# A depthwise convolution with weights made from the pooled input: the last batch in another form from its first tile on, poolings reordered, and loads in pairs

**Trace summary.** How to read it: one execution, slowest core, us unless ns; L and a number is a source line. 1 busy time by engine, 2 the same in 40 slices (tenths; PEclk the granted TensorE clock), 3 DMA queues, 4 the chain that set the end, 5 groups by cost and what they waited for, 6 DMA issues and landing times.

```text
span 1270.9 us, 8078 instructions
## 1 busy us (share of the span) xinstructions
PE 1002.0 (79%) x2562; PEld 456.3 (36%) x2562; DVE 934.1 (74%) x795; ACT 821.9 (65%) x817; POOL 193.4 (15%) x86
## 2 busy tenths in 40 slices
PE   0003998896789899889599899988948989988885
PEld 0003543442333544334243354344423435333331
DVE  0000887795777888888487888888848787999997
ACT  6878598632676659843366658883256674777774
POOL 0000000000000000000000000000000000899998
PEclk9999999999899899999799989999979998999998
DMA  8999899999999999999999999999999995699996
GB/s 355 422 423 425 351 425 427 427 426 426 427 426 427 407 385 428 426 426 427 426 426 426 428 373 426 426 427 427 426 426 426 426 417 235 275 424 426 423 426 286
DMA packets 71630, 517.61 MB, mean 407 GB/s; under 512 B 8642, under 2 KB 9538, under 8 KB 9636
## 3 DMA queue, kind: packets, MB, share of 16 engines
q1 hardware_dynamic: 43940, 315.76, 59.8%
q10 hardware_dynamic: 27648, 201.34, 37.6%
HBM read 315.74 MB, written 201.33 MB: 407 GB/s over the span
## 4 chain that ended last, share of the span: by engine, by line
DMA 59%; DVE 21%; ACT 10%; issue 5%; PE 3%; SPq 1%; POOLq 0%; DVEq 0%; ACTq 0%
DMA slots<-x_dram 31%; DMA out_dram<-outs 28%; DVE outs L634 7%; ACT outs L431 6%; DVE tile_ps L634 4%; ACT slots L398 3%; PE tile_ps L497 3%; DVE outs L637 3%; DVE slots L637 2%; DVE outs L658 2%; DVE tile_ps L666 2%; DVE sums L630 1%; ACT outs L430 1%; POOLq L163 0%; DVE outs L673 0%
## 5 line engine op out<-in xcount | busy, mean ns | idle before, releaser
L497 PE MATMUL tile_ps<-slots,mats 128*128 128x510 f32 (+3 forms) x2154 | 943.0, 592 | 124.3 <-DVE outs L658 104.6
L634 DVE SCALAR_TENSOR_TENSOR outs<-slots,taps,outs 128x1020 f32<-128x1020 f32 (+1 forms) x444 | 569.1, 1282 | 185.7 <-ACT outs L431 174.9
L497 PEld LDWEIGHTS tile_ps<-slots,mats 128*128 128x128 f32 x2154 | 406.6, 193 | 651.6 <-issue 644.9
L398 ACT ACTIVATE slots<-slots 128x2048 f32<-128x2048 f32 x183 | 347.7, 1900 | 104.0 <-DMA slots<-x_dram 104.0
L431 ACT ACTIVATE outs<-slots,bias_sb,taps 128x2040 f32<-128x2040 f32 x148 | 306.7, 2072 | 0.0
L430 ACT ACTIVATE outs<-bias_sb 128x8 f32<-128x8 f32 x148 | 31.4, 212 | 272.0 <-DMA out_dram<-outs 220.7
L658 DVE TENSOR_TENSOR outs<-outs,tile_ps 128x1024 f32<-128x1024 f32 x148 | 179.7, 1214 | 4.2 <-PE tile_ps L497 4.0
L370 POOL TENSOR_SCALAR_AFFINE_SELECT mats<-taps 128x128 f32<-128x128 f32 x34 | 16.6, 510 | 1047.8 <-PE tile_ps L497 543.3
L497 PE MATMUL tile_ps<-w_sb 128*48 128x144 f32 x164 | 26.9, 321 | 121.0 <-ACT slots L398 116.4
L382 POOL TENSOR_TENSOR outs<-outs,slots 128x1792 f32<-128x1792 f32 x23 | 92.1, 4005 | 21.3 <-DVE outs L637 20.8
L449 ACT ACTIVATE slots<-slots,bias_sb,taps 128x2040 f32<-128x2040 f32 x44 | 91.4, 2076 | 0.0
(11 more groups left out here) (35 smaller groups left out, 75.2 us busy)
## 6 DMA issues: line engine op xcount, KB each, us to landing
slots<-x_dram SPq DMA_DIRECT2D x284, 1024.0 KB, 18.7
out_dram<-outs ACTq DMA_DIRECT2D x171, 1024.0 KB, 9.1
out_dram<-slots ACTq DMA_DIRECT2D x21, 1024.0 KB, 9.9
slots<-x_dram SPq DMA_DIRECT2D x8, 2048.0 KB, 27.4
halo<-x_dram SPq DMA_DIRECT2D x12, 64.0 KB, 16.1
w_sb<-w_dram SPq DMA_DIRECT2D x2, 144.0 KB
w_sb<-w_dram SPq DMA_DIRECT2D x1, 72.0 KB
w_sb<-b_dram SPq DMA_DIRECT2D x2, 3.0 KB
```

Of the source, the lines that this page charges most:

```text
L398: act.activation(x_t, x_t, ACT.Copy, accum_out=to).then_inc(pooled, 1)
L497: return nc.tensor.matmul(out_ap, lhsT, rhs, start=start, stop=stop)
L634: return V.scalar_tensor_tensor(o, xr, tap(n, k), o, ALU.mult, ALU.add)
```

**Starting point.**

| what | before |
|---|---|
| median of 3 runs | 1269.81 us (1269.38 to 1272.62) |
| profiled execution, its own time | 1272.58 us |
| its span | 1270.9 us |
| busy: PE, DVE, ACT, POOL | 1002.0, 934.1, 821.9, 193.4 us |
| moved by DMA | 517.61 MB, mean 407 GB/s over the span |
| chain that ended last | DMA 59%, DVE 21%, ACT 10%, issue 5%, PE 3% |
| loads of 1 MB | 284, median 18.7 us from issue to landing |
| loads of 2 MB | 8, median 27.4 us |
| stores of 1 MB | 171 from the output buffers (9.1 us), 21 from places of x (9.9 us) |

**Reference program.**

```python
b, c, h, w = x.shape                                   # 4, 192, 256, 256, float32
pooled = x.mean(axis=(2, 3))
t = pooled @ w1.T                                      # 192 -> 48
t = gamma * (t - running_mean) * rsqrt(running_var + EPS) + beta
t = relu(t)
wt = (t @ w2.T + b2).reshape(b * DIM, 1, 3, 3) * MASK  # 4 of the 9 taps are kept: three above, one left
out = conv_general_dilated(x.reshape(1, b * c, h, w), wt, (1, 1), padding 1, feature_group_count=b * DIM)
out = out + bias                                       # one value for each channel
```

**Change tried.** The GpSimd form now begins with the first tile of the last batch; its output and scratch buffers take other places, and no tile of the last batch is loaded again before that batch's fourth tile is done (before, three were loaded at the end of the third batch). The places are shifted by one, so that pairs of tiles lie side by side, and in the first three batches most loads bring two tiles at once; a pair waits until both places are free. At the beginning the order of loads is another. At a change DVE sums two leading tiles (second batch) or one (later ones) in place of three, and ACT sums the others after it has started the second tile. The network's results lie in other parts of PSUM, so the second tile's matmuls wait for all taps, and the taps of the second and third groups are computed after the first tile is done. Blank lines are left out of the diff.

```diff
--- before.py
+++ after.py
@@ -36,91 +36,98 @@
 S = 24
 LEAD = 3
 KEEP = S - LEAD
 OTHERS = TPB - KEEP
 PASS = 6
+EARLY = 15
 OUT = 3
 BUSY = TPB - LEAD
 MIXED = 8
+LATEST = 2
 BANK = 512
-LAST = 4
-ZS = 3
+FIRST_L = NT - TPB
+ZS = LEAD
 XO = 3
-DEAD = ZS + XO
 GR = 7
-FIRST_L = NT - TPB + LAST
-LIVE = S - DEAD
+LIVE = S - ZS - XO
 HI = 64
 KH = GPB * TAPS // 2
 PARTS = ((0, TAPS), (TAPS, KH), (KH, GPB * TAPS))
-assert TPB % S == 0 and (OTHERS - LEAD) % PASS == 0 and PASS == 2 * LEAD
+assert TPB % S == 0 and (OTHERS - LEAD) % PASS == 0 and PASS == 2 * LEAD and LEAD + EARLY + LATEST < KEEP
+def place(b, i):
+    if b == B - 1 and i >= KEEP:
+        return 1 + XO + (i - KEEP) % LIVE
+    return (i + 1) % S
 def ring(m):
-    return (KEEP + (m if m < LEAD else (m - LEAD) % PASS)) % S
-def order(pb, kind, m):
-    return pb * (TPB - LEAD) + (m if kind == "pass" else OTHERS + m)
+    k = m if m < LEAD else (m - LEAD) % PASS
+    return place(0, KEEP + k)
 def late_turn(j):
-    return NT - TPB + DEAD + (j - LEAD) * 7 // 5
-def place(b, i):
-    return S - LIVE + (i - S) % LIVE if b == B - 1 and i >= S else i % S
+    return FIRST_L + XO + j * 7 // 5
 def steps():
     before, at = [], [[] for _ in range(NT)]
-    before += [("pass", 0, m) for m in range(OTHERS)] + [("keep", 0, r) for r in range(KEEP)]
+    before += [("pass", 0, m) for m in range(LEAD)] + [("keep", 0, LEAD + r) for r in range(EARLY)]
+    before += [("pass", 0, m) for m in range(LEAD, OTHERS)]
+    before += [("keep", 0, r) for r in range(KEEP) if not LEAD <= r < LEAD + EARLY]
     before += [("pass", 1, m) for m in range(LEAD)]
-    for b in range(B):
-        if b < B - 1:
-            todo = [("pass", b + 1, m) for m in range(LEAD, OTHERS)]
-            todo += [("again", b, j) for j in range(OTHERS - MIXED)]
-            late = [("again", b, j) for j in range(OTHERS - MIXED, OTHERS)]
-            for r in range(KEEP):
-                todo.append(("keep", b + 1, r))
-                if r % 2:
-                    todo += late[r // 2:r // 2 + 1]
-            for i in range(BUSY):
-                at[b * TPB + i] += todo[len(todo) * i // BUSY:len(todo) * (i + 1) // BUSY]
-            nxt = [("pass", b + 2, m) if b + 2 < B else ("again", b + 1, m) for m in range(LEAD)]
+    for b in range(B - 1):
+        todo = [("pass", b + 1, m) for m in range(LEAD, OTHERS)]
+        todo += [("again", b, j) for j in range(OTHERS - MIXED)]
+        late = [("again", b, j) for j in range(OTHERS - MIXED, OTHERS)]
+        for r in range(KEEP):
+            todo.append(("keep", b + 1, r))
+            todo += {3: late[0:2], 7: late[2:4], 11: late[4:6], 15: late[6:7], 17: late[7:8]}.get(r, [])
+        for i in range(BUSY):
+            at[b * TPB + i] += todo[len(todo) * i // BUSY:len(todo) * (i + 1) // BUSY]
+        if b + 2 < B:
             for k in range(LEAD):
-                at[b * TPB + BUSY + k].append(nxt[k])
-        else:
-            for j in range(LEAD, OTHERS):
-                at[late_turn(j)].append(("again", b, j))
+                at[b * TPB + BUSY + k].append(("pass", b + 2, k))
+    for j in range(OTHERS):
+        at[late_turn(j)].append(("again", B - 1, j))
     return before, at
 BEFORE, LOADS = steps()
 LAG = 2
 LATE = 3
-LATEST = 2
 def slot_of(load):
     kind, b, m = load
-    return ring(m) if kind == "pass" else m if kind == "keep" else place(b, KEEP + m)
+    return ring(m) if kind == "pass" else place(b, m if kind == "keep" else KEEP + m)
 def pair_of(load):
     kind, b, m = load
-    return ("keep", 0, m - m % 2) if kind == "keep" and b == 0 and LEAD < m < KEEP - 1 else load
+    i = m if kind == "keep" else KEEP + m
+    if kind == "pass":
+        two = m >= LEAD
+    elif kind == "keep":
+        two = i < TPG if b else LEAD < i < LEAD + EARLY
+    else:
+        two = b < B - 1 and S <= i < 2 * S - 2
+    return (kind, b, m - 1) if two and i % 2 else load
 def counts():
@@ -138,12 +145,19 @@
 LANDS = counts()
+def by_dve(load):
+    kind, b, m = load
+    return kind == "pass" and b and m < (2 if b == 1 else 1)
 def pools():
     at = [[] for _ in range(NT + LAG)]
+    at[0] += [x for x in BEFORE[TPB:] if not by_dve(x)]
     for n, loads in enumerate(LOADS):
         for x in loads:
             kind, b, m = x
-            if kind == "pass" and m >= LEAD:
+            if kind == "pass" and not by_dve(x):
                 at[n + LAG if n % TPB < BUSY else n // TPB * TPB + TPB].append(x)
             elif kind == "keep":
@@ -153,6 +167,9 @@
 POOLS = pools()
+ORDER = {x: k for k, x in enumerate(BEFORE[:TPB] + [x for at in POOLS for x in at])}
+LEADS = {x: k for k, x in enumerate(x for b in range(1, B) for x in [("pass", b, m) for m in range(LEAD)] if by_dve(x))}
 def conv_kernel(nc, x, w1, gamma, beta, mean, var, w2, b2, bias, out):
@@ -186,10 +203,11 @@
         tile_ps = [ctx.enter_context(nc.psum_tensor(f"tile_ps{i}", [P, FREE], F32)) for i in range(2)]
         conv_ps = [ps[:, 0:AF] for ps in tile_ps]
-        hid_ps = tile_ps[0][:, AF:AF + BANK]
-        taps_ps = [tile_ps[0][:, AF + BANK:], tile_ps[1][:, AF:AF + BANK], tile_ps[1][:, AF + BANK:]]
+        hid_ps = conv_ps[0][:, 0:BANK]
+        taps_ps = [conv_ps[0][:, BANK:], conv_ps[1][:, 0:BANK], conv_ps[1][:, BANK:]]
         landed = [sem(f"landed{i}") for i in range(S)]
         stored = [sem(f"stored{i}") for i in range(OUT + XO)]
@@ -221,9 +239,6 @@
...
         def out_place(n):
             if n < FIRST_L:
                 return n % OUT
-            k = (n - FIRST_L) % (OUT + XO)
-            return (FIRST_L + k) % OUT if k < OUT else k
+            return (n - FIRST_L) % (OUT + XO)
         def out_buf(n):
             k = out_place(n)
-            return outs[:, k * FREE:(k + 1) * FREE] if k < OUT else slot(ZS + k - OUT)
+            return outs[:, k * FREE:(k + 1) * FREE] if k < OUT else slot(place(B - 1, k - OUT))
         def stores_of(k, n):
             return 16 * sum(out_place(m) == k for m in range(n))
         def z_buf(n):
-            return slot((n - FIRST_L) % ZS)
+            return slot(place(0, KEEP + (n - FIRST_L) % ZS))
         def tap(n, k):
             b, g = n // TPB, n % TPB // TPG
@@ -274,46 +288,53 @@
                 if below:
                     sp.wait_ge(edge_done, m + 2)
-            def load(what):
+            def pooled_by_all(what):
+                if what in LEADS:
+                    sp.wait_ge(lead_pooled, LEADS[what] + 1)
+                else:
+                    sp.wait_ge(pooled, ORDER[what] + 1)
+            def wait_place(what):
                 kind, b, m = what
-                s, _ = LANDS[what]
                 if kind == "pass":
                     if m < LEAD:
                         if b == 1:
-                            sp.wait_ge(pooled, order(0, "pass", OTHERS - PASS + m) + 1)
+                            pooled_by_all(("pass", 0, OTHERS - PASS + m))
                         elif b > 1:
                             freed((b - 1) * TPB - LEAD + m)
                     elif m < 2 * LEAD:
-                        if b:
-                            sp.wait_ge(lead_pooled, LEAD * (b - 1) + m - LEAD + 1)
-                        else:
-                            sp.wait_ge(pooled, order(b, "pass", m - LEAD) + 1)
+                        pooled_by_all(("pass", b, m - LEAD))
                     elif m < 3 * LEAD:
                         if b:
                             freed((b - 1) * TPB + m - 2 * LEAD)
                     else:
-                        sp.wait_ge(pooled, order(b, "pass", m - PASS) + 1)
-                    i = KEEP + m
+                        pooled_by_all(("pass", b, m - PASS))
                 elif kind == "keep":
                     if b:
                         freed((b - 1) * TPB + S + m)
                     elif m < LEAD:
-                        sp.wait_ge(pooled, order(0, "pass", OTHERS - LEAD + m) + 1)
-                    i = m
-                else:
-                    i = KEEP + m
-                    if m < PASS and b < B - 1:
-                        sp.wait_ge(pooled, order(b + 1, "pass", OTHERS - PASS + m) + 1)
-                    elif b == B - 1 and i >= S:
+                        pooled_by_all(("pass", 0, OTHERS - LEAD + m))
+                else:
+                    if b == B - 1:
                         freed(late_turn(m))
+                    elif m < PASS:
+                        pooled_by_all(("pass", b + 1, OTHERS - PASS + m))
                     else:
-                        freed(b * TPB + i - S)
-                if pair_of(("keep", b, m + 1)) == what:
-                    src = x_g[b * GPB + i // TPG][:, i % TPG * FREE:(i % TPG + 2) * FREE]
-                    sp.dma_start(slots[:, s * FREE:(s + 2) * FREE], src).then_inc(landed[s], 16)
-                else:
-                    sp.dma_start(slot(s), x_dram(b, i)).then_inc(landed[s], 16)
+                        freed(b * TPB + KEEP + m - S)
+            def load(what):
+                kind, b, m = what
```

(88 more changed lines are left out.)

**After the run.** New time over old: 1.0248, so slower.

The changed kernel takes 1302.06 us (median of 4, 1301.33 to 1304.79) against 1271.21 us before in the same measurement: a ratio of 1.0248, with a 95% interval of 1.0229 to 1.0267. It is slower by 31 us, where about 6 us faster was forecast.

What follows compares the result with a forecast made beforehand. Transfers were taken to set the pace until the last batch, and DVE's chain after the last change. About -4 us in the last batch and -1 us at each of two changes gave 1264 us, between 1256 and 1273.

Steps and rivals of the forecast that it cites:

- Loads by pairs move the same bytes, so they gain nothing there by themselves: Until the last batch, where transfers set the pace: loading by pairs gains nothing, at best keeping the queue full.
- the worst case, at 1278 us: Between 130 and 1040 us: pairs hold back loads behind them, the queue runs dry, about 1278 us; slower had chance 0.15.
- busy transfers as the test: From 690 to 910 us: transfers busy throughout at 419 GB/s, so they set the pace, with DVE busy 186 of 220 us.
- the last batch, -4 us: Last batch: four tiles at 4.16 us save 5.1, tap wait costs 2, moved loads save perhaps 1; about -4 us.
- The wait for the taps: Last batch: the second tile's matmuls wait for the first tile and all taps, an estimated cost of 2 us.
- the three loads moved out of the third batch: Three loads move from the third batch's busy end into the holes after the last change, saving perhaps 1 us.
- -1 us at each of two changes: Poolings moved to ACT end the first tile 3 to 4 us earlier; the second gives most back: -1 us per change.

**Why the prediction was wrong.**

**The main cause.** Loads by pairs cost 37 us: the changed kernel took 1302.1 us, and with loads of one tile 1265.1 us, all else of the change kept (and seven pairs at the start); before it was 1271.2. Taken away one after the other, the pairs' cost falls into three parts of like size. With each pair loaded by two transfers, in packets of 8 KB in place of 16, at the same waits, the kernel took 1290.1 us: 12 us. With each tile also counted as landed when it is in itself, 1275.1: 15 us. With each tile also waiting for its own place alone, 1265.1: 10 us. Another order of removal could share them otherwise; that wasn't tried.

**Wrong: "Loads by pairs move the same bytes, so they gain nothing there by themselves", and so the sum charged nothing for them.** This is the step that failed: the term put at nothing measured 37 us. That a pair might start late was named as the worst case, at 1278 us; late issue was real but only 10 of 37 us. Two mechanisms were missing:

- *Joint landing.* The first tile of a pair can't be summed or used until the second is in, and its place comes free later. In a ring of places this holds up the loads behind it. Counting tiles singly gave 15 us back, and the dips in GB/s between the changes of batch went with it. The traces show the queue of loads run thinner: between 475 and 730 us, 5.8 MB of loads were issued and not yet landed on average without pairs, 5.6 with the common wait alone, and 5.1 with joint landing too.
- *Packets.* A pair goes in packets of 16 KB (611 ns), a store in packets of 8 KB (309 ns). As an estimate, if an engine takes a packet of each queue in turn (a packet of the profile for each turn), the eight packets that each of 16 engines moves of a store take 8 x (309 + 611) ns = 7.4 us in place of 8 x (309 + 309) = 4.9; measured landing went from 9.1 to 11.1 us, and back to 9.1 with packets of 8 KB. Only three output buffers serve the first three batches, so ACT's wait for a free one rose from 220.7 to 325.3 us. The counterpart, single loads left at 8 KB and each store split into two with packets of 4 KB, made that wait 355.9 us (197.0 with whole stores) and the time 1309 us with no late pair, in one run; twice the number of stores may have a part in that. That the engines alternate by packet is inferred from these numbers; the profile's records don't tell the engines apart. The Trainium skill, "DMA: Bandwidth & Descriptors", section "Queues, rings and completion order", states it: each engine goes round the queues it has work for, packet by packet. The landing times here agree: 2.0 us longer, by the estimate 8 x (611 - 309) ns = 2.4.

**Wrong in what it looked for: busy transfers as the test.** The prediction took the transfers for busy up to the last batch and asked only whether a late pair would let the queue run dry. From 690 to 910 us the transfers' share was 1.00 before and after, at 419 and 408 GB/s, so the share did not show the loss.

**Right in sum: the last batch, -4 us.** In the kernel without pairs it took 208.7 us with its change, before 212.7. The four tiles after the first took 17.8 us in place of 21.8: one step of 5.3 us, then 4.2 each. The wait for the taps cost about 1.2 us, not the 2 estimated; the three loads moved out of the third batch, counted at 1 us, brought nothing there that shows (the third batch with its change took 307.2 us, before 307.3). The two misses cancel.

**Wrong: -1 us at each of two changes.** The prediction let the first tile after a change end 3 to 4 us earlier and the second tile give most of that back. In the kernel without pairs, the first tile came 1.5 and 3.4 us earlier (12.5 and 10.9 us after the last tile, before 14.0 and 14.3), but the second came 2.9 and 2.1 us later (21.9 and 21.3 us, before 19.0 and 19.2): the wait for the taps took back more than all of it. The taps of the second and third groups now stand behind the poolings on ACT, PE waits for these taps, and DVE for PE. At the change to the third batch (ACT, PE, DVE, in the kernel without pairs):

```profile
749.66 1.91 ACT L415 ACTIVATE slots<-slots 128x2048 f32<-128x2048 f32 x1 [1.39 <-DMA slots<-x_dram]
...
751.57 0.22 ACT L436 ACTIVATE taps<-tile_ps 128x2 f32<-128x2 f32 x2
...
751.93 10.50 PE L514 MATMUL tile_ps<-slots,mats 128*128 128x512 f32 x20 [1.92 <-ACT taps L436]
...
759.04 1.22 DVE L679 TENSOR_TENSOR outs<-outs,tile_ps 128x1024 f32<-128x1024 f32 x1 [5.38 <-PE tile_ps L514]
```

Neither gain nor loss reached the end: at the 41st tile of these two batches both kernels stood level (264.9 and 264.7 us after the last tile of the preceding batch, before 264.8 and 265.1), and a batch with its change took 307.5 and 307.2 us, before 306.9 and 307.3.

**Not forecast:** 4 us gained up to the end of the first batch (431.4, before 435.4), with the new order of loads there; which part of the change does this wasn't tested. So it is partly luck that the kernel without pairs, at 1265.1 us, lies near the 1264 forecast: the last batch gave its 4 us, the changes gave nothing, and the start gave what no term of the sum held.

**To carry to other kernels.**

Joining loads changes three things besides their number: when the load may start, when its first half may be used, and how the transfer engines share their time between queues with packets of different size. This kernel's transfers already ran at 426 GB/s with loads of 1 MB, and joining them won nothing and lost on all three. Look at GB/s by slice, at the landing time of the other queue's transfers, and at who waits for a buffer, not at the busy share.

**What was not expected of the hardware.**

With stores beside them, 7% of the 16 KB load packets between 475 and 750 us took more than 1.2 times their median, up to 1.7 us; of the 8 KB load packets of the kernel before, between 460 and 730 us, 0.1% did. During the loading ahead of the first tile, without stores, the 16 KB packets took 614 ns on average with next to no such tail. The size of the packets alone does not make the tail: with each pair loaded by two transfers in packets of 8 KB, at the same waits, 2.5% of the load packets between 475 and 730 us were that long, and 0.04% once each tile counted as landed by itself. So the share counts time that moves few bytes; what the long packets wait for was not settled. And large packets were hardly cheaper by the byte: 26.8 GB/s per engine at 16 KB (16384 B in 611 ns) and 26.5 at 8 KB. The Trainium skill, "DMA: Bandwidth & Descriptors", section "Bandwidth", has the rate of loads issued from GpSimd grow with the size of a transfer, 341 GB/s at 1 MB and 425 at 16 MB. This case's loads are issued from SyncE and stand in a queue, and the trace of the kernel before shows 426 GB/s at 1 MB already, loads and stores together, with 6 MB of loads issued and not yet landed on average (475 to 730 us), and 422 with such loads alone (50 to 70 us).
